# Sums of plain groups taken three at a time behind six couples, and later transposes placed in front of a burst

**Profile.** One profiled execution on the slowest core, in us unless ns is written; L12 is line 12 of the kernel. 1 busy time (PEld: TensorE's weight loads), 2 busy tenths in 40 slices (PEclk: granted clock), 3 DMA queues, 4 the chain that ended last, 5 costly groups with the idle time before them and its releaser, 6 DMA issues.

```text
span 227.2 us, 2835 instructions
## 1 busy us (share of the span) xinstructions
PE 220.8 (97%) x1104; PEld 78.5 (35%) x1104; DVE 167.8 (74%) x178; ACT 38.4 (17%) x63; POOL 161.5 (71%) x134
## 2 busy tenths in 40 slices
PE   4999999999999999999999999999999999999996
PEld 1433343333333333333333333233333333333340
DVE  2589939777857878788788789998998999900111
ACT  2501541051051050100500200401005100001111
POOL 3778777777777777777777779999999999800000
PEclk9999999999999999999999999999999999999999
DMA  5961125644245153414172953333031000000000
GB/s 140 273 223 24 26 46 134 170 107 87 81 97 140 32 149 88 118 29 118 26 190 49 320 161 101 82 105 92 0 95 40 6 3 0 0 0 0 0 3 0
DMA packets 10710, 19.06 MB, mean 84 GB/s; under 512 B 3789, under 2 KB 4045, under 8 KB 10568
## 3 DMA queue, kind: packets, MB, share of 16 engines
q1 hardware_dynamic: 7060, 14.95, 22.2%
q0 software_dynamic: 3328, 3.41, 8.1%
q10 hardware_dynamic: 308, 0.51, 0.7%
HBM read 15.19 MB, written 0.00 MB: 67 GB/s over the span
## 4 chain that ended last, share of the span: by engine, by line
PE 96%; DMA 1%; ACT 1%; SPq 0%; DVE 0%; issue 0%
PE t_ps L529 51%; PE z_ps L489 20%; PE tr_ps L475 7%; PE t_ps L544 5%; PE tr_ps L464 3%; PE t_ps L572 3%; PE z_ps L475 3%; PE tr_ps L544 2%; PE t_ps L513 1%; DMA prod<-id_spread 1%; PE z_ps L579 1%; ACT e_pair L359 1%; PE tr_ps L548 0%; DVE spread L415 0%; ACT rows L396 0%
## 5 line engine op out<-in xcount | busy, mean ns | idle before, releaser
L335 POOL DMA_INDIRECT rows<-table,idx x104 | 100.7, 968 | 34.7 <-issue 31.4
L529 PE MATMUL t_ps<-e_pair,k_sb 64*128 64x512 f32 x496 | 117.3, 606 | 0.9 <-ACT e_pair L359 0.7
L444 DVE TENSOR_TENSOR prod<-t_ps,e_pair 128x1024 f32<-128x1024 f32 x72 | 83.4, 1217 | 23.8 <-PE t_ps L529 23.6
L529 PEld LDWEIGHTS t_ps<-e_pair,k_sb 64*128 64x128 f32 x496 | 43.8, 186 | 70.9 <-issue 39.7
L344 POOL TENSOR_TENSOR prod<-prod,half 128x1024 f32<-128x1024 f32 x26 | 60.6, 2367 | 1.5 <-DVE half L444 1.4
L489 PE MATMUL z_ps<-prod,const 128*32 128x512 f32 x392 | 48.1, 599 | 0.0
L444 DVE TENSOR_TENSOR half<-t_ps,e_quad 128x1024 f32<-128x1024 f32 x26 | 30.7, 1218 | 2.4 <-PE t_ps L529 2.3
L444 DVE TENSOR_TENSOR prod<-t_ps,e_quad 128x1024 f32<-128x1024 f32 x26 | 30.5, 1214 | 0.0
L359 ACT COPY e_pair<-tr_ps 128x512 f32<-128x512 f32 x14 | 8.2, 587 | 124.6 <-PE tr_ps L464 112.5
L408 DVE TENSOR_SCALAR e_quad<-prod,row_numbers 125x512 f32<-125x512 f32 x48 | 20.8, 497 | 3.6 <-ACT prod L352 2.1
L489 PEld LDWEIGHTS z_ps<-prod,const 128*32 128x32 f32 x392 | 9.8, 109 | 29.8 <-issue 23.3
(11 more groups left out here) (31 smaller groups left out, 35.1 us busy)
## 6 DMA issues: line engine op xcount, KB each, us to landing
k_sb<-kernel_t SPq DMA_DIRECT2D x15, 512.0 KB, 3.9
e_quad<-e_pair SPq DMA_DIRECT2D x56, 64.0 KB, 2.0
rows<-table,idx POOLq DMA_INDIRECT x104, 2.8
w_sb<-w SPq DMA_DIRECT2D x1, 1024.0 KB
half<-table SPq DMA_DIRECT2D x4, 224.0 KB
w_sb<-w SPq DMA_DIRECT2D x1, 512.0 KB
half<-table ACTq DMA_DIRECT2D x2, 224.0 KB
dense_sb<-dense_t SPq DMA_DIRECT2D x1, 256.0 KB
```

The costliest lines, as they stand in the source:

```text
L335: nc.gpsimd.indirect_dma_start(out=rows[:, i // 2, t, EMBED * (i % 2):EMBED * (i % 2 + 1)], out_offset=None, in_=tables[f], in_offset=bass ...
L444: nc.vector.tensor_tensor(ring[:, home(k)].rearrange("p (n b) -> p n b", n=2), t_ps[:, k % T_RING], meets, ALU.mult).then_inc(prod_done, 1)
L529: last = nc.tensor.matmul(t_ps[:, k % T_RING, bank, :], k_sb[side, k % (K_RING * K_GROUP), :], e_pair[side, pair, :], start=True, stop=True)
```

**Starting point.**

| what | before |
|---|---|
| median of 3 runs | 228.59 us (228.08 to 229.3) |
| the profiled execution, its own time | 228.96 us |
| its span | 227.2 us |
| PE busy | 220.8 us (97%) |
| DVE busy | 167.8 us (74%) |
| POOL busy | 161.5 us (71%) |
| ACT busy | 38.4 us (17%) |
| chain that ended last | PE 96% of the span |
| granted TensorE clock | 1.00 |

**Task.**

```python
e = jnp.stack([tbl_f[ids[:, f]] for f in range(32)], axis=1)   # 512 x 32 x 64
row, col = np.triu_indices(32, k=1)                            # 496 products
z = jnp.einsum('bni,oni,bno->bn', e[:, row], kernel, e[:, col])
h = jnp.concatenate([z, dense_ctx], axis=1)                    # 496 + 16 columns
h = jnp.maximum(h @ W_top1 + b_top1, 0.0)                      # 512
h = jnp.maximum(h @ W_top2 + b_top2, 0.0)                      # 256
y = h @ W_top3                                                 # 512 x 1
```

**Modification.** Plain groups are summed in bursts of three, behind runs of six couples, instead of two behind four. A burst ends where the chunk ends or where quad groups begin, so group 15, group 31 and the groups 32 and 33 have bursts of their own. Worked out from the two rules, the plain bursts before stand behind the couples 6, 10, 14, ... 70 (17 bursts), and after the change behind 8, 14, 20, 26, 32, 34, 40, 46, 52, 58, 64, 66 and 70 (13 bursts). The bursts of the quad groups, behind the couples 81, 85, ... 121, stay. Each pair from 8 on is transposed directly in front of the last burst that lies at least `LEAD` couples ahead of its own place.

| pair | transposed behind couple, before | after | its first couple |
|---|---|---|---|
| 4, 5, 6, 7 | 6, 10, 14, 21 | 6, 10, 14, 21 | 7, 11, 15, 22 |
| 8, 9, 10 | 26, 34, 42 | 26, 34, 40 | 30, 38, 46 |
| 11, 12 | 53, 64 | 52, 64 | 57, 68 |
| 13, 14, 15 | 76, 88, 101 | 70, 85, 101 | 80, 92, 105 |

```diff
-LAG, QUAD_LAG, BURST = 3, 10, 2
+LAG, QUAD_LAG, BURST = 3, 10, 3
 BURST_AFTER = {}
 _next = 0
 for _k in range(NC):
+
+    _limit = min([NG] + [g for g in range(_next, NG) if GROUPS[g][1:3] != GROUPS[_next][1:3]])
     _ready = _next
-    while _ready < NG and ends(_ready) + (QUAD_LAG if GROUPS[_ready][1] else LAG) <= _k + 1:
+    while _ready < _limit and ends(_ready) + (QUAD_LAG if GROUPS[_ready][1] else LAG) <= _k + 1:
         _ready += 1
-    _ready = min([_ready] + [g for g in range(_next + 1, NG) if GROUPS[g][2] != GROUPS[_next][2]])
-    if _ready - _next >= (1 if GROUPS[_next][1] else BURST) or _ready > _next and _ready < NG and (
-            GROUPS[_ready][2] != GROUPS[_next][2]):
+    if _ready - _next >= (1 if GROUPS[_next][1] else BURST) or _next < _ready == _limit < NG:
         BURST_AFTER[_k] = range(_next, _ready)
         _next = _ready
...
 for _q in range(4, PAIRS):
-    TRANSPOSE_AFTER.setdefault(FIRST_OF[_q] - 1 - (LEAD if _q >= LEAD_FROM else 0), []).append(_q)
+    _at = FIRST_OF[_q] - 1
+    if _q >= LEAD_FROM:
+        _at = max(k for k in BURST_AFTER if k <= _at - LEAD)
+    TRANSPOSE_AFTER.setdefault(_at, []).append(_q)
```

**Estimate beforehand.** The prediction took TensorE to bound the plain stage; its terms, -1.4 - 0.6 + 3.0 + 0.2 + 1.9 + 0.6, gave +3.7 us, of which overlaps might take 0.3 back. It forecast 231.9 us, between 230.0 and 233.4.

**Effect.** New time over old: 1.0179, so slower.

| what | before | after |
|---|---|---|
| median | 228.94 us (228.08 to 229.51, 4 runs) | 232.82 us (232.5 to 233.37, 4 runs) |
| ratio, 95% interval | | 1.0179 (1.0154 to 1.0204) |
| the profiled execution, its own time and span | 228.96 and 227.2 us | 232.86 and 231.1 us |
| PE busy | 220.8 us (97%) | 223.4 us (97%) |
| DVE busy | 167.8 us (74%) | 167.3 us (72%) |

What follows compares the result with a forecast made beforehand.

Steps and rivals of the forecast that it cites:

- Four bursts fewer save 1.4 us: Switching between couples and bursts in the plain stage: about 0.35 us per run with its burst does not grow; saves 1.4 us.
- Transposes of pairs 11, 12 and 14 that cut a run no longer, 0.6 us; pair 13's moved in front of a burst, 0.6 us lost: Moved transposes: three stop splitting runs, saving 0.2 us each; pair 13's leaves a stretch where DVE is the limit, adding 0.6.
- In a long run TensorE meets a full ring of three slots; seven runs of six stall 0.43 us each, 3.0 us: Plain runs of six: TensorE meets the full ring at its fifth or sixth couple, 0.43 us a run, adding 3.0 us.
- The run of five behind pair 7's transpose, 0.2 us: The cut run behind couple 21 may add 0.2 us.
- The copies of pairs 4 and 5 come too late, 1.9 us: Couples 7 and 11 wait for ScalarE's copy and the run is split: about 0.95 us each, adding 1.9 together.
- Overlaps of the waits may take 0.3 back: Across the added waits: a wait for the copy lets DVE catch up, which may take 0.3 us back from the sum.
- The prediction's way to the other side: Stall only in quad stage, bursts hide pairs 4 and 5's copies: 227.2 us; chance of faster by over 0.5%: 0.07.

**Why the prediction was right, and where its sizes were short.**

It was right on the side, and 232.82 us lies in its range of 230.0 to 233.4. The likeliest time, 231.9 us, was 0.9 too low: 0.35 of that is the kernel before, which measured 228.94 in the comparison where 228.59 had been read, and 0.1 is its own figure against its own sum (228.59 and 3.4 are 232.0). The rest is the size of the stall and the overlaps, both below, less a start that happened to be earlier (0.32 us).

The main cause of the slowdown is that runs of six couples fill the three slots of `t_ps`, and TensorE then goes at VectorE's pace of 1.15 us per couple for its own 0.86. It was shown by halving VectorE's work on the plain couples (the products of their second banks were left out), with TensorE's instructions the same in number, order and shape: the changed kernel came down from 232.8 to 228.3 us, a run of six from 5.85 to 5.35 us, and the distance to the kernel before, halved likewise, from 3.9 to 0.4 us. That kernel makes the same six couples in one go, so the length of a run costs nothing by itself.

- *Four bursts fewer save 1.4 us.* It holds: 17 bursts more, made by sums of one group at a time, cost 0.34 us each, so four save 1.4. By the Trainium skill ("TensorEngine Tiling (Array Packing)", Key Properties), "changing tiling mode (not just tile) drains the TensorE". The trace agrees in that going from the couples' 64x128 to the sums' 128x32 and back costs time beside the work itself, the 0.34 us; whether a drain is what costs it, no run here shows.
- *Transposes of pairs 11, 12 and 14 that cut a run no longer, 0.6 us; pair 13's moved in front of a burst, 0.6 us lost.* It holds: with the new places alone the kernel took 229.15 us, ratio 1.0004, and the trace from the first couple to the first layer is 165.34 us long in both.
- *In a long run TensorE meets a full ring of three slots; seven runs of six stall 0.43 us each, 3.0 us.* The mechanism is right, the size was off. To the next start the seven runs take 5.85, 5.87, 5.87, 5.87, 5.78, 5.78 and 5.87 us, together 40.9, and seven runs without the stall 37.45 (5.35 each with VectorE's work halved). That is 3.4 us. The size was taken from the single such run before, at 5.78 us, which is among the shortest. The ring was to be full at the fifth or sixth couple: the loads wait for VectorE from the fourth on, but a run of four loses nothing (3.63 us with either amount of VectorE's work), one of five 0.25, one of six 0.50 and one of seven 0.77 us.
- *The run of five behind pair 7's transpose, 0.2 us.* It takes 4.75 us, and 4.50 with VectorE's work halved: 0.25.
- *The copies of pairs 4 and 5 come too late, 1.9 us.* It holds as counted against the kernel before: each waits 0.67 us, takes 0.08 more around it and cuts a run for 0.2. Taking the waits away gave back only 1.4 us by the trace (1.6 by the medians), since VectorE then caught up no longer during them and a further run of six, at 5.78 us, met the full ring.
- *Overlaps of the waits may take 0.3 back.* This step failed. With the sizes measured the terms give -1.4 - 0.6 + 3.4 + 0.25 + 1.9 + 0.6 = +4.2 us, and from the first couple to the first layer the trace grew by 4.21. Nothing was given back there: that VectorE catches up during a wait was already in the sum, which counted only the seven unbroken runs. The profiled execution is 3.9 us longer only because its first couple began 0.32 us earlier than in the one before.

The prediction's way to the other side, that the stall belongs to the quad stage and the copies stay hidden, is refuted by both: runs of six among the plain couples (5.78 to 5.87 us) stalled as much as the one where the quad groups begin (5.78), and two waits for the copy of 0.68 and 0.67 us stand in the trace.

In the Trainium skill ("Perfetto Trace Analysis", Optimization Strategy) a gap that repeats on the engine that should be saturated is read as a sign that there may be no room for the next tile. The trace agrees, with the turn that the gap is not printed as PE's idle time: the couples start 1.13 us apart for 0.86, while the row of the couples shows 5.92 us without a gap.

**What to carry to other kernels.**

Between two engines with a ring of n slots, a run that the faster engine makes in one go should end before it is n slots ahead. Here the faster one gains 0.29 us per couple, and four couples fit where six do not. Making runs longer still saves switches (0.34 us each), but here each run of six loses 0.5 us, more than the switch. A piece of other work inside a longer run, such as a transpose, can then be worth more there than in front of a burst (0.32 us for a cut after the second couple, nothing for one after the first). When the bursts move, everything that was hidden behind one has to move too: two transposes kept their couples and their copies were no longer covered, 1.4 us.

**What the runs showed that was not expected.**

The moment at which the first couple starts differs from one profiled execution to another, 31.31 to 32.58 us over eight kernels, one execution each, whose instructions up to there are the same; what sets it stays open. That is more than the 0.7 us by which two of them were to be told apart, and their medians (232.82 and 232.89 us) hid a difference that the stretch behind it shows (169.55 and 168.85 us). A difference of a few tenths of a per cent is better read from the stretch that the change touches.

With the new places of the transposes alone, the middle of the kernel was as long as before to 0.01 us, although pairs 11 to 14 had moved. The terms cancelled by chance.
